# Fusion kernel on one core: the work by rows in a stream of 128-row tiles over two pairs of batches, in place of three 94-row tiles for each pair

## Chip, cores and metric

The kernel runs on one core of a Trainium2 chip. The metric is the device time of one execution in microseconds (us); the less the better. TensorE does the matrix products (PE in the profile, and PEld for its loading of the stationary operand), VectorE is DVE, ScalarE is ACT, GpSimd is POOL, and SyncE (SP) issues every DMA of the kernel from one queue that runs in order (SPq).

## What is computed

Sixty-four batches of 141 rows by 512 columns are built from 64 rows of a state-space kernel (made from `x` and small matrices in a stage of its own) and 77 rows of text. Then come one attention layer and one linear layer, each on a normalised copy and each added to its input:

```python
h = _L0_tok_ref(L0_tok_A, L0_tok_B, x, L0_tok_log_dt, 512)      # 64 x 64 x 512
h = jnp.concatenate([h, txt], axis=1)                           # 64 x 141 x 512
h = h + _L0_attn_ref(_layernorm(h, axis=-1), L0_attn_w_qkv, L0_attn_b_qkv, L0_attn_w_out, L0_attn_b_out)
h = h + _L0_ffn_ref(_layernorm(h, axis=-1), L0_ffn_weight, L0_ffn_bias)
```

The attention has 32 query heads of 16 in 8 groups and softmax over 141 keys. The weights of the linear layer are rounded to -1, 0 or 1 times one scale. To keep precision with f16 products, an operand is held as two f16 pieces, a high one and the rest ("lo"), so one product of two such operands takes three matmuls.

## The kernel before

The first 460 us make the 64 rows of every batch (`state_space_kernel`) and write them to `kernel_tokens` in memory. Everything after is `blocks`, which goes over 32 pairs of batches. One pair has 282 rows.

Two kinds of work alternate. The **work by rows** goes over tiles of `TILE` = 94 rows, `NT` = 3 to a pair: `LOAD` of the rows, statistics (`LN1S`, `LN1`), normalising (`LN1Y`), splitting into pieces (`LN1P`, on ACT and POOL), transposing (`T1`, 8 transposes and a copy by VectorE to `normed_t`); after attention the output projection in two halves (`Oa`, `O`, 12 matmuls of 512 columns, line 979), evacuation with `RELOAD`ed rows and bias (`BO`), a second normalisation (`LN2S` to `LN2P`), `T2`, the linear layer (`F`, 8 matmuls of 512 columns, line 989), `BF` and `STORE`. The **work by batches and pairs** is untouched by the change: `QK` and `V` (projections, lines 950 and 968), `SPILL` and `QKLOAD` (queries and keys through memory into `q_stack` and `k_stack`, 9 DMAs), `S` (scores, maximum per row taken by VectorE), `MP` and `MT` (the maxima cut into pieces and transposed, line 1019), `MMOVE` (two DMAs of them into `q_stack`), `E` (scores transposed, exponential on ACT; the first two of a batch, line 1036, need `MMOVE`), `PV` (lines 1053, 1060), and the chain `SUMS`, `SLOAD`, `RECIP`, `SSTORE`, `BCAST`, `OYM`, `OUT`, which divides by the row sums and makes `attn_out_t`.

What each engine does in which order is written by hand in the table `ORDER`: one list for an engine, repeated every pair, in which `KIND.k.b@off` stands for tile or unit k of batch b of the pair `off` pairs ahead. The loops are unrolled. Engines meet by semaphores alone; each buffer of the work by rows holds one pair, so a buffer of tile k comes free for tile k of the next pair. `normed_t` is single, `attn_out_t` double. Two PSUM banks (`p_gen`) serve T1, T2, QK, V, O, F and MT in turn; before each use TensorE waits for the evacuation of the bank's last user (`free_bank`). The DMAs of a pair are 60: 11 for LOAD, 11 for RELOAD and 6 for STORE among them. A run of rows is cut in two where its length is no multiple of 16 (`even_runs`).

## Time and profile before

| | |
|---|---|
| median of 3 runs | 2036.31 us (2033.9 to 2039.08) |
| the profiled execution's own time | 2034.6 us |
| its span | 2032.8 us |
| mean granted TensorE clock | 0.971 of full speed |

The profile is a page of that one execution and answers on its trace. Its numbers are those of one run whose time lies 1.7 us under the median. A row of groups gives line, engine, operation, output and inputs, shapes and count, then busy time and the mean of one in ns, then the idle time before. Matmuls overlap, so the mean of one is longer than the busy time it adds; how long TensorE is taken by a step is read from the chain in order of time, where a piece ends as the next begins.

### The profile page before, as it was taken

How to read it: one execution, taken by the hardware profiler on the slowest of the kernel's cores; microseconds unless marked ns; L12 is line 12 of the kernel's file. 1: busy time of each engine (PE TensorE's matmuls, PEld its weight loads, DVE VectorE, ACT ScalarE, POOL GpSimd, SP SyncE). 2: the span in 40 equal slices, each digit the busy share in tenths (PEclk: the TensorE clock that was granted, in tenths of full speed). 3: DMA queues.
4: the chain of work that ended last, by engine and by line, in shares of the span. 5: the costliest groups of instructions: out<-in, count | busy, mean ns of one | idle time of the engine just before them, and what ended most of it. 6: DMA issues, size and time to landing. Idle time of an engine off the chain costs nothing.

```text
span 2032.8 us, 51708 instructions
## 1 busy us (share of the span) xinstructions
PE 1902.0 (94%) x19488; PEld 1384.4 (68%) x19488; DVE 1499.1 (74%) x3353; ACT 1069.5 (53%) x2362; POOL 914.9 (45%) x1055
## 2 busy tenths in 40 slices
PE   5999999994589999999999999999999999999996
PEld 5999999984456666666666666666666666666553
DVE  5555555572657888888888888888888888888754
ACT  2444333441256566655665566656655666556551
POOL 6000000101225566555566565556655655556545
PEclk8999999997799999999999999999999999999897
DMA  3100111101645555665555556655555556655521
GB/s 111 35 25 24 32 36 36 36 21 50 94 75 98 114 119 110 116 111 106 103 111 115 119 110 110 111 112 104 107 116 117 107 109 114 111 106 106 100 61 50
DMA packets 133866, 180.26 MB, mean 89 GB/s; under 512 B 39954, under 2 KB 71826, under 8 KB 133458
## 3 DMA queue, kind: packets, MB, share of 16 engines
q1 hardware_dynamic: 133652, 177.40, 43.8%
q8 instruction: 135, 2.21, 0.5%
q14 instruction: 79, 0.65, 0.1%
HBM read 114.58 MB, written 52.32 MB: 82 GB/s over the span
## 4 chain that ended last, share of the span: by engine, by line
PE 51%; SPq 10%; DMA 9%; issue 3%; DVE 1%; POOL 1%; ACT 1%; ACTq 0%; POOLq 0%; DVEq 0%
PE p_gen L950 10%; PE p_gen L979 7%; PE p_gen L989 7%; DMA q_stack<-zero_rows 6%; PE p_scores L1013 5%; PE p_scores_t L1031 5%; PE p_attn_even L1060 3%; PE p_gen L968 3%; PE p_attn_even L1053 3%; PE p_gen L941 2%; DMA row_sums<-attn_odd 2%; PE p_attn_odd L1053 2%; SPq L904 2%; PE p_scores L1010 2%; SPq L858 2%
## 5 line engine op out<-in xcount | busy, mean ns | idle before, releaser
L1090 ACT ACTIVATE probs_t<-p_scores_t,f_exp 128x282 f32<-128x282 f32 x1152 | 537.7, 496 | 359.4 <-PE p_scores_t L1031 315.2
L1264 DVE TENSOR_REDUCE row_max<-p_scores 128x3 f32<-128x423 f32 (+1 forms) x896 | 493.7, 569 | 118.9 <-PE p_scores L1013 107.9
L979 PE MATMUL p_gen<-wo_t,attn_out_t 128*94 128x512 f16 x1152 | 277.8, 379 | 0.0
L1031 PE MATMUL p_scores_t<-q_stack,k_stack 96*128 96x282 f16 x1024 | 262.8, 289 | 6.7 <-ACT probs_t L1090 5.5
L950 PE MATMUL p_gen<-normed_t,wq_t 128*128 128x282 f16 x1920 | 262.8, 287 | 1.5 <-DVE normed_t L1216 0.7
L1013 PE MATMUL p_scores<-k_stack,q_stack 96*128 96x141 f16 x2048 | 217.7, 228 | 26.1 <-DMA q_stack<-zero_rows 21.7
L1126 POOL TENSOR_TENSOR ln_rstd<-ln_var_eps,minus_half 94x3 f32<-94x3 f32 x64 | 55.3, 864 | 390.4 <-DVE ln_var_eps L1198 387.5
L950 PEld LDWEIGHTS p_gen<-normed_t,wq_t 128*128 128x128 f16 x1920 | 183.1, 98 | 47.1 <-DVE normed_t L1216 0.9
L1013 PEld LDWEIGHTS p_scores<-k_stack,q_stack 96*128 96x128 f16 x2048 | 158.7, 99 | 76.4 <-DMA q_stack<-zero_rows 25.1
L979 PEld LDWEIGHTS p_gen<-wo_t,attn_out_t 128*94 128x94 f16 x1152 | 136.8, 123 | 77.9 <-issue 0.4
L989 PE MATMUL p_gen<-wf_t,normed_t 128*94 128x512 f16 x768 | 184.8, 385 | 0.0
L1130 POOL TENSOR_TENSOR normed_pieces<-h_rows,normed_pieces 94x512 f16<-94x512 f32 x96 | 110.1, 1160 | 155.3 <-ACT normed_pieces L1097 155.3
L334 PE MATMUL s_pq<-step_krylov,step_t 128*128 128x129 f32 (+6 forms) x896 | 175.2, 289 | 0.0
L1031 PEld LDWEIGHTS p_scores_t<-q_stack,k_stack 96*128 96x128 f16 x1024 | 95.1, 98 | 111.1 <-ACT probs_t L1090 36.3
L1147 POOL TENSOR_TENSOR qk_pieces<-qk_f,qk_pieces 128x282 f16<-128x282 f32 x160 | 111.9, 706 | 107.2 <-DVE qk_pieces L1229 107.2
L203 POOL TENSOR_TENSOR a_raw<-a_raw,half_steps 128x512 f32<-128x512 f32 x16 | 16.7, 1042 | 311.8 <-DVE m_back L359 307.9
L1075 ACT ACTIVATE qk_f<-p_gen,bq,f_qkv 128x282 f32<-128x282 f32 x160 | 93.5, 584 | 118.1 <-PE p_gen L950 118.1
L333 PE MATMUL s_pa<-step_t,step_krylov 128*128 128x128 f32 x768 | 148.4, 275 | 0.3
L941 PE MATMUL p_gen<-ident,normed_pieces 94*128 94x94 f16 x1536 | 100.6, 212 | 46.9 <-POOL normed_pieces L1130 22.7
L509 DVE COPY step_krylov<-s_pq 128x512 f32<-128x512 f32 x112 | 77.3, 690 | 85.3 <-PE s_pq L334 84.3
L1164 POOL TENSOR_TENSOR attn_even<-attn_even,row_sums_spread 128x282 f32<-128x282 f32 x128 | 102.5, 812 | 79.5 <-DMA row_sums_spread<-row_sums_inverse 79.2
L334 PEld LDWEIGHTS s_pq<-step_krylov,step_t 128*128 128x128 f32 x896 | 137.0, 192 | 0.0
(158 smaller groups left out, 3857.6 us busy)
## 6 DMA issues: line engine op xcount, KB each, us to landing
q_stack<-stack_scratch SPq DMA_DIRECT2D x128, 282.0 KB
...
k_stack<-stack_scratch SPq DMA_DIRECT2D x128, 70.5 KB
...
```

The source lines that it names most:

```text
L333: pe.matmul(pa[c][:, h, :], nx[c][:, h, 0:P], dt_[c][:, h, :], start=True, stop=True)
L334: ins = pe.matmul(pq[c][:, h, 0:P + n], dt_[c][:, h, :], nx[c][:, h, 0:P + n], start=True, stop=True)
L941: ins = pe.transpose(gen16(kind, k)[:, TILE * j:TILE * j + TILE], xp[w][:, k, j // KB, P * (j % KB):P * (j % KB) + P], T.ident16[0:TILE, 0 ...
L950: ins = pe.matmul(gen[bank_of(kind, k)][:, 0:2 * S], T.wq[:, lw, f, k, :], xt[1][:, lx, f, :], start=(n == 0), stop=(n == 3 * KB - 1))
L979: ins = pe.matmul(gen[bank_of("O", k)][0:TILE, :], ot[p.par][:, lo_, r, TILE * k:TILE * k + TILE], T.wo[:, lw, r, :], start=(r == 0 and n ...
L989: ins = pe.matmul(gen[bank_of(kind, k)][0:TILE, :], xt[2][:, lx, f, TILE * k:TILE * k + TILE], T.wf[:, f, :], start=(n == 0), stop=(n == 2 ...
L1013: ins = pe.matmul(dst, lhs, ks[0:MROWS, g, S * b:S * b + S], start=True, stop=True)
L1031: ins = pe.matmul(pst[k % 2][:, 0:2 * S], T.ks[p.par][0:MROWS, g, S * b:S * b + P], T.qs[p.par][0:MROWS, g, c0:c0 + 2 * S], start=True, st ...
L1090: act.activation(pt[b][:, g, 2 * S * h:2 * S * h + 2 * S], pst[k % 2][:, 0:2 * S], ACT.Exp, scale=T.f_exp[:, 0:1]).then_inc(e_exp, 1)
L1130: pool.tensor_tensor(xp[w][:, k, 1, :], normed(w, k, p), xp[w][:, k, 0, :], ALU.subtract).then_inc(lo_ready[w], 1)
L1147: pool.tensor_tensor(view(1), y, view(0), ALU.subtract).then_inc(q_lo, 1)
L1264: dve.tensor_reduce(mx[:].rearrange("p r g -> p (r g)")[:, j0:j0 + n], psc[k % 2][:, 0:S * n].rearrange("p (j t) -> p j t", j=n), AX.X, AL ...
```

## The change

One tile has 128 rows and the tiles run on over two pairs, 564 rows: four full tiles and one of 52, 5 in place of 6 for two pairs, 80 in place of 96 in all. The buffers by rows become rings of three tiles, and each tile has its own loads, statistics, stores and waits, with semaphores for each ring place. `LN1` and `LN2` are done for every tile (80 times each, on one column) instead of once for a pair (32 times each, on three). `normed_t` of the first norm and `attn_out_t` are single buffers of 564 columns, `normed_t` of the second a ring of two tiles. The lists of `ORDER` now repeat every two pairs, and a tile's offset counts tiles. The order of all engines is new.

```diff
-TILE = 94
-NT = 2 * S // TILE
+TILE = 128
+QUAD = 4 * S
+NT = -(-QUAD // TILE)
+TILES = B // 4 * NT
+RING = 3
...
+class Tile:
+
+
+    def __init__(self, n):
+        self.n, self.slot, self.quad, self.k = n, n % RING, n // NT, n % NT
+        self.t0 = TILE * self.k
+        self.rows = min(TILE, QUAD - self.t0)
+        self.cols = slice(self.t0, self.t0 + self.rows)
...
+    def last_batch(self):
+
+        return 4 * self.quad + (self.t0 + self.rows - 1) // S + 1
+
+    def last_pair(self):
+
+        return 2 * self.quad + (self.t0 + self.rows - 1) // (2 * S) + 1
...
-        LOAD.0.0@3 BCAST.0.1@-1 RELOAD.0.0@-1 SUMS.0.0@0 SPILL.0.0@2 STORE.0.0@-2 SLOAD.0.0@0 STORE.1.0@-2
...
+        MMOVE.0.0@1 STORE.0.0@-5 QKLOAD.0.0@2 STORE.0.0@-4 SSTORE.0.0@0 SUMS.0.1@0 LOAD.0.0@10 LOAD.0.0@11 BCAST.0.0@0
...
-        S.13.0@1 PV1.0.0@0 E.4.1@0 T2.2.0@-2 E.5.1@0 F.0.0@-2 E.6.1@0 E.7.1@0 S.0.1@1 F.1.0@-2 E.8.1@0 E.9.1@0 F.2.0@-2 S.1.1@1
...
+        QK.4.0@2 E.2.1@0 S.9.0@1 E.3.1@0 S.10.0@1 PV1a.0.0@0 S.11.0@1 PV1b.0.0@0 S.12.0@1 PV1.0.0@0 S.13.0@1 E.4.1@0 T2.0.0@-5
+        S.0.1@1 E.5.1@0 T2.0.0@-4 E.6.1@0 S.1.1@1 E.7.1@0 F.0.0@-5 E.8.1@0 S.2.1@1 E.9.1@0 F.0.0@-4 E.10.1@0 S.3.1@1 S.4.1@1
...
+def program(engine):
+
+    steps = ORDER[engine]
+    reach = [off // PER_SLOT.get(kind, 2) for kind, k, b, off in steps]
+    for slot in range(-max(reach) - 1, B // 4 - min(reach) + 1):
+        for kind, k, b, off in steps:
+            at = PER_SLOT.get(kind, 2) * slot + off
+            if 0 <= at < (TILES if kind in TILE_KINDS else PAIRS):
+                yield kind, k, b, at
...
-H_EDGES = sorted({0, TK, S, S + TK, 2 * S} | {TILE * i for i in range(NT + 1)})
-H_RUNS = [run for a, z in zip(H_EDGES, H_EDGES[1:]) for run in even_runs(a, z)]
-STORE_RUNS = even_runs(0, TILE)
+H_EDGES = sorted({S * i + t for i in range(4) for t in (0, TK)} | {TILE * i for i in range(NT)} | {QUAD})
+H_RUNS = [[run for a, z in zip(H_EDGES, H_EDGES[1:]) if a // TILE == k for run in even_runs(a, z)] for k in range(NT)]
+STORE_RUNS = [even_runs(0, Tile(k).rows) for k in range(NT)]
+
+
+def transfers(runs, n):
+
+    return sum(len(runs[m % NT]) for m in range(n % RING, n + 1, RING))
...
-        hx = sb("h_rows", [TILE, NT, D], F32)
-        hr = sb("h_again", [TILE, NT, D], F32)
...
-        xp = {w: sb(f"normed_pieces{w}", [TILE, NT, 2, D], F16) for w in (1, 2)}
-        xt = {w: sb(f"normed_t{w}", [P, 2, KB, 2 * S], F16) for w in (1, 2)}
...
+        hx = sb("h_rows", [TILE, RING, D], F32)
+        hr = sb("h_again", [TILE, RING, D], F32)
...
+        xp = {w: sb(f"normed_pieces{w}", [TILE, RING, 2, D], F16) for w in (1, 2)}
+        xt1 = sb("normed_t1", [P, 2, KB, QUAD], F16)
+        xt2 = sb("normed_t2", [P, 2, 2, KB, TILE], F16)
...
-        ot = [sb(f"attn_out_t{i}", [P, 2, R, 2 * S], F16) for i in range(2)]
+        ot = sb("attn_out_t", [P, 2, R, QUAD], F16)
...
-                            if not p.first():
-                                sp.wait_ge(lo_ready[1], p.at(NT))
+                            if p.n >= RING:
+                                sp.wait_ge(lo_ready[1], p.n - RING + 1)
                             for dst, src in h_parts(hx, p):
-                                sp.dma_start(dst, src).then_inc(h_loaded, 16)
+                                sp.dma_start(dst, src).then_inc(h_loaded[p.slot], 16)
...
+                            sp.wait_ge(taken["F"], p.n + 1)
+                            dst = out.rearrange("(q b) t d -> q (b t) d", b=4)[p.quad]
+                            for a, z in STORE_RUNS[p.k]:
+                                sp.dma_start(dst[p.t0 + a:p.t0 + z, :], h2[a:z, p.slot, :]).then_inc(out_stored[p.slot], 16)
+
...
-                            pe.wait_ge(taken["T1"], p.at(NT, NT))
-                            free_bank(p, kind, k)
+                            pe.wait_ge(taken["T1"], tiles_of(p))
...
-                                pe.wait_ge(o_hi, p.at(4, 4))
-                                pe.wait_ge(o_lo, p.at(4, 4))
-                                free_bank(p, "O", k)
+                                pe.wait_ge(o_hi, 2 * p.last_batch())
+                                pe.wait_ge(o_lo, 2 * p.last_batch())
+                                free_bank("O", p.n)
                             for r in (range(0, R // 2) if kind == "Oa" else range(R // 2, R)):
                                 for n, (lo_, lw) in enumerate(((0, 0), (0, 1), (1, 0))):
-                                    ins = pe.matmul(gen[bank_of("O", k)][0:TILE, :], ot[p.par][:, lo_, r, TILE * k:TILE * k + TILE],
+                                    ins = pe.matmul(gen_of("O", p.n)[0:p.rows, :], ot[:, lo_, r, p.cols],
                                                     T.wo[:, lw, r, :], start=(r == 0 and n == 0), stop=(r == R - 1 and n == 2))
                             if kind == "O":
...
-                            pe.wait_ge(taken["T2"], p.at(NT, k + 1))
-                            free_bank(p, kind, k)
+                            pe.wait_ge(taken["T2"], p.n + 1)
...
-                                    ins = pe.matmul(gen[bank_of(kind, k)][0:TILE, :], xt[2][:, lx, f, TILE * k:TILE * k + TILE],
+                                    ins = pe.matmul(gen_of(kind, p.n)[0:p.rows, :], xt2[:, p.n % 2, lx, f, 0:p.rows],
...
-                            if not (p.turn is None and p.off < 2) and b == 0 and k == 0:
-                                act.wait_ge(done["O"], p.at(NT, -NT))
-                            act.copy(ot[p.par][:, 0, 2 * k:2 * k + 2, S * b:S * b + S],
+                            c0 = 2 * S * p.par + S * b
+                            if not p.early() and k == 0:
+                                act.wait_ge(done["O"], NT * (p.off // 2 - 1) + (c0 + S - 1) // TILE + 1)
+                            act.copy(ot[:, 0, 2 * k:2 * k + 2, c0:c0 + S],
...
-                            pool.wait_ge(ln_ve[w], p.at(1, 1))
-                            pool.tensor_tensor(rs[w][:], ve[w][:], T.minus_half[0:TILE, 0:NT], ALU.pow).then_inc(ln_rs[w], 1)
+                            pool.wait_ge(ln_ve[w], p.n + 1)
+                            pool.tensor_tensor(rs[w][0:p.rows, p.slot:p.slot + 1], ve[w][0:p.rows, p.slot:p.slot + 1], T.minus_half[0:p.rows, 0:1],
+                                               ALU.pow).then_inc(ln_rs[w], 1)
...
-                            dve.wait_ge(ln_step[w], p.at(2, 1))
-
-                            dve.sem_inc(ln_gate[w], 1)
-                            for t in range(NT):
-                                ins = dve.bn_aggr(mv[w][:, t, :], st[w][:, t, :])
-                            ins.then_inc(ln_step[w], 1)
-                            dve.wait_ge(ln_step[w], p.at(2, 2))
-
-                            dve.tensor_scalar(ve[w][:], mv[w][:, :, 1], EPS, LN_SCALE ** -2, ALU.add, ALU.mult).then_inc(ln_ve[w], 1)
+                            dve.wait_ge(ln_stats[w], p.n + 1)
+                            dve.bn_aggr(mv[w][0:p.rows, p.slot, :], st[w][0:p.rows, p.slot, :]).then_inc(ln_mean[w], 1)
+                            dve.wait_ge(ln_mean[w], p.n + 1)
+
+                            dve.tensor_scalar(ve[w][0:p.rows, p.slot:p.slot + 1], mv[w][0:p.rows, p.slot, 1:2], EPS, LN_SCALE ** -2,
+                                              ALU.add, ALU.mult).then_inc(ln_ve[w], 1)
                         elif kind in ("LN1Y", "LN2Y"):
                             w = int(kind[2])
...
+                            if w == 1:
+
+                                if p.quad > 0:
+                                    seen = Pair(p.last_pair() - 3)
+                                    dve.wait_ge(done["QK"], seen.at(R + 1, R + 1))
+                                    dve.wait_ge(done["V"], seen.at(2, 2))
+                                dst = xt1[:, :, :, p.cols]
+                            else:
+                                if p.n >= 2:
+                                    dve.wait_ge(done["F"], p.n - 1)
+                                dst = xt2[:, p.n % 2, :, :, 0:p.rows]
+                            dve.tensor_copy(dst, src).then_inc(taken[kind], 1)
```

For two pairs SyncE now issues 106 DMAs instead of 120: LOAD 18 for 22, RELOAD 18 for 22, STORE 6 for 12.

**TensorE, between the second transposes and the linear layer.** `normed_pieces` to `p_gen` are the 8 transposes of T2, `wf_t` the 8 matmuls of F, `p_scores` is S and `p_scores_t` is E. Before:

```order
L941 MATMUL p_gen<-ident,normed_pieces 128x94 x8
L1031 MATMUL p_scores_t<-q_stack,k_stack 128x282
L989 MATMUL p_gen<-wf_t,normed_t 94x512 x8
L1031 MATMUL p_scores_t<-q_stack,k_stack 128x282 x2
L1013 MATMUL p_scores<-k_stack,q_stack 128x141 x3
L989 MATMUL p_gen<-wf_t,normed_t 94x512 x8
L1031 MATMUL p_scores_t<-q_stack,k_stack 128x282 x2
L989 MATMUL p_gen<-wf_t,normed_t 94x512 x8
L1013 MATMUL p_scores<-k_stack,q_stack 128x141 x3
L1019 MATMUL p_gen<-ident,row_max_pieces 16x128 x5
```

After:

```order
L1002 MATMUL p_gen<-ident,normed_pieces 128x128 x8
L1076 MATMUL p_scores<-k_stack,q_stack 128x141 x3
L1094 MATMUL p_scores_t<-q_stack,k_stack 128x282
L1002 MATMUL p_gen<-ident,normed_pieces 128x128 x8
L1094 MATMUL p_scores_t<-q_stack,k_stack 128x282
L1076 MATMUL p_scores<-k_stack,q_stack 128x141 x3
L1094 MATMUL p_scores_t<-q_stack,k_stack 128x282
L1052 MATMUL p_gen<-wf_t,normed_t 128x512 x8
L1094 MATMUL p_scores_t<-q_stack,k_stack 128x282
L1076 MATMUL p_scores<-k_stack,q_stack 128x141 x3
L1094 MATMUL p_scores_t<-q_stack,k_stack 128x282
L1052 MATMUL p_gen<-wf_t,normed_t 128x512 x8
```

Before, F starts when all three T2 of the pair are done, and the first F is two steps behind the last T2 but uses the first. After, two tiles go through together, and the first F has six short steps between itself and its T2.

**TensorE, the steps ahead of a batch's first E.** These are the last steps between a batch's MT and the E that needs its moved maxima (`k_stack_rem`). Before:

```order
L1031 MATMUL p_scores_t<-q_stack,k_stack 128x282
L968 MATMUL p_gen<-wq_t,normed_t 128x128 x12
L968 MATMUL p_gen<-wq_t,x_rem 128x128 x12
L1031 MATMUL p_scores_t<-q_stack,k_stack 128x282
L979 MATMUL p_gen<-wo_t,attn_out_t 94x512 x6
L1031 MATMUL p_scores_t<-q_stack,k_stack 128x282 x2
L1013 MATMUL p_scores<-k_stack,q_stack 128x141 x6
L979 MATMUL p_gen<-wo_t,attn_out_t 94x512 x6
L1036 MATMUL p_scores_t<-q_stack,k_stack_rem 32x282 x16
```

After, at the shortest of the four places of this kind in two pairs:

```order
L1094 MATMUL p_scores_t<-q_stack,k_stack 128x282
L1031 MATMUL p_gen<-wq_t,normed_t 128x128 x12
L1031 MATMUL p_gen<-wq_t,x_rem 128x128 x12
L1094 MATMUL p_scores_t<-q_stack,k_stack 128x282
L1076 MATMUL p_scores<-k_stack,q_stack 128x141 x6
L1042 MATMUL p_gen<-wo_t,attn_out_t 128x512 x6
L1076 MATMUL p_scores<-k_stack,q_stack 128x141 x3
L1099 MATMUL p_scores_t<-q_stack,k_stack_rem 32x282 x16
```

One half of an O (`wo_t`) stands here instead of two, and fewer S and E.

**SyncE's queue, loading rows.** `h_rows` is LOAD; `row_sums_spread` is BCAST. Before, eleven DMAs of a pair stand together (ten shown):

```order
L858 DMA h_rows<-in_txt 16x512
L858 DMA h_rows<-in_txt 14x512
L858 DMA h_rows<-in_txt 32x512
L858 DMA h_rows<-in_txt 15x512
L858 DMA h_rows<-kernel_tokens 32x512
L858 DMA h_rows<-kernel_tokens 15x512
L858 DMA h_rows<-kernel_tokens 16x512
L858 DMA h_rows<-kernel_tokens 1x512
L858 DMA h_rows<-in_txt 64x512
L858 DMA h_rows<-in_txt 13x512
L914 DMA row_sums_spread<-row_sums_inverse 128x1x564
```

After, the same for two tiles:

```order
L919 DMA h_rows<-kernel_tokens 64x512
L919 DMA h_rows<-in_txt 64x512
L919 DMA h_rows<-in_txt 13x512
L919 DMA h_rows<-kernel_tokens 64x512
L919 DMA h_rows<-in_txt 48x512
L919 DMA h_rows<-in_txt 3x512
L975 DMA row_sums_spread<-row_sums_inverse 128x1x564
```

The loads are split by tiles and stand at more places of the queue, each behind a wait of its own.

## Rows read from the trace of the kernel before

**Rows 1.** The page: busy time by engine, and the shares of the chain that ended last.

```profile
PE 1902.0 (94%) x19488; PEld 1384.4 (68%) x19488; DVE 1499.1 (74%) x3353; ACT 1069.5 (53%) x2362; POOL 914.9 (45%) x1055
...
PE 51%; SPq 10%; DMA 9%; issue 3%; DVE 1%; POOL 1%; ACT 1%; ACTq 0%; POOLq 0%; DVEq 0%
```

**Rows 2.** Windows: length, busy PE PEld DVE ACT POOL (x instructions), clock, DMA share, GB/s.

```profile
640.00:1900.00 1260.00, 1243.87 (x13833) 823.71 (x13832) 1072.41 (x2302) 762.58 (x1693) 738.79 (x864) 1.00 0.57 111
460.00:640.00 180.00, 123.93 (x1322) 86.48 (x1322) 92.42 (x222) 72.69 (x151) 47.99 (x63) 0.82 0.44 80
1900.00:2033.00 133.00, 108.20 (x858) 60.40 (x856) 68.64 (x134) 50.79 (x119) 61.55 (x65) 0.86 0.30 64
```

**Rows 3.** TensorE in order of time (start us, us): the transposes of the maxima.

```profile
714.06 0.45 PE L1019 MATMUL p_gen<-ident,row_max_pieces 128*16 128x128 f16 x5
...
1804.56 0.45 PE L1019 MATMUL p_gen<-ident,row_max_pieces 128*16 128x128 f16 x5
```

**Rows 4.** Chain in order of time (start us, us), around 1700 us.

```profile
1678.71 12.54 DMA q_stack<-zero_rows
...
1706.53 0.34 PE p_gen L941 x8
1706.86 0.12 PE p_scores_t L1031
...
1709.14 1.73 PE p_gen L989 x8
...
1712.84 0.19 PE p_scores L1013 x3
...
1720.03 1.29 PE p_gen L979 x6
```

**Rows 5.** Groups by shape: the row steps on VectorE, GpSimd and ScalarE.

```profile
L1138 POOL TENSOR_TENSOR h_again<-h_again,bo 94x512 f32<-94x512 f32 x96 | 125.6, 1322 | 0.0
...
L1130 POOL TENSOR_TENSOR normed_pieces<-h_rows,normed_pieces 94x512 f16<-94x512 f32 x96 | 110.1, 1160 | 155.3 <-ACT normed_pieces L1097 155.3
...
L1216 DVE COPY normed_t<-p_gen 128x752 f16<-128x752 f16 x192 | 103.2, 538 | 25.8 <-PE p_gen L941 22.9
...
L1204 DVE TENSOR_SCALAR h_rows<-h_rows,ln_mean_var,ln_rstd 94x512 f32<-94x512 f32 x96 | 93.5, 976 | 2.0 <-POOL ln_rstd L1126 2.0
...
L1249 DVE SCALAR_TENSOR_TENSOR h_after_attention<-p_gen,f_out,h_again 94x512 f32<-94x512 f32 x96 | 71.7, 747 | 61.1 <-PE p_gen L979 61.1
L1254 DVE SCALAR_TENSOR_TENSOR h_after_attention<-p_gen,f_ffn,h_after_attention 94x512 f32<-94x512 f32 x96 | 71.1, 741 | 49.7 <-PE p_gen L989 47.3 <-POOL h_after_attention L1135 2.3
...
L1185 DVE BATCH_NORM_STATS2 ln_stats<-h_rows 94x6 f32<-94x512 f32 x96 | 64.9, 679 | 24.6 <-DMA h_rows<-in_txt 24.6
...
L1097 ACT CAST normed_pieces<-h_rows 94x512 f16<-94x512 f32 x96 | 58.5, 612 | 22.2 <-DVE h_rows L1204 22.1
...
L1126 POOL TENSOR_TENSOR ln_rstd<-ln_var_eps,minus_half 94x3 f32<-94x3 f32 x64 | 55.3, 864 | 390.4 <-DVE ln_var_eps L1198 387.5
...
L1198 DVE TENSOR_SCALAR ln_var_eps<-ln_mean_var 94x3 f32<-94x3 f32 x64 | 15.3, 239 | 2.2
```

**Rows 6.** Waits between 640 and 1900 us: us in total, times, longest.

```profile
PE p_scores L1013 <- DMA q_stack<-zero_rows: 9.3, 10, 1.6
```

**Rows 7.** Issues of SyncE's queue in order of time (start us, us).

```profile
1807.96 1.39 SPq L886 DMA_DIRECT2D q_stack<-row_max_t  x2
...
1833.35 1.90 SPq L858 DMA_DIRECT2D h_rows<-in_txt  x4
```

**Rows 8.** TensorE in order of time, 1812 us.

```profile
1812.86 0.42 PE L1036 MATMUL p_scores_t<-q_stack,k_stack_rem 96*32 96x282 f16 x8
```

**Rows 9.** VectorE near the end, in order of time (start us, us).

```profile
2013.20 0.75 DVE L1249 SCALAR_TENSOR_TENSOR h_after_attention<-p_gen,f_out,h_again 94x512 f32<-94x512 f32 x1 [1.12 <-PE p_gen L979]
...
2029.40 0.75 DVE L1254 SCALAR_TENSOR_TENSOR h_after_attention<-p_gen,f_ffn,h_after_attention 94x512 f32<-94x512 f32 x1 [0.98 <-PE p_gen L989]
```

**Rows 10.** Chain in order of time (start us, us): the first projection.

```profile
495.11 9.89 PE p_gen L950 x60
```

More of the change, by code:

```diff
@@ L679 @@
 PSUM_USERS = ("T1", "T2", "QK", "F", "V", "O", "MT")
-PER_PAIR = {"T1": NT, "T2": NT, "QK": R + 1, "F": NT, "V": 2, "O": NT, "MT": 2}
-USES = [(kind if kind != "Oa" else "O", k if kind != "MT" else b, off) for kind, k, b, off in ORDER["PE"]
-        if kind in PSUM_USERS and kind != "O" or kind == "Oa"]
-def use_of(kind, k):
-    return next(i for i, u in enumerate(USES) if u[0] == kind and u[1] == k)
-def bank_of(kind, k):
-    return use_of(kind, k) % 2
-def bank_before(pair, kind, k):
-    at = use_of(kind, k)
-    slot = pair.plus(-USES[at][2])
-    for back in range(4):
-        uses = [(i, u) for i, u in enumerate(USES) if i % 2 == at % 2 and (back > 0 or i < at)]
-        for i, u in reversed(uses):
-            before = slot.plus(u[2] - back)
-            if before.real():
-                return u[0], u[1], before
-    return None
+PER_PAIR = {"QK": R + 1, "V": 2, "MT": 2}
@@ L706, in rem_group, with bank_plan @@
+def bank_plan():
+    bank, before, last, n = {}, {}, [None, None], 0
+    for kind, k, b, at in program("PE"):
+        if kind == "O" or kind not in PSUM_USERS and kind != "Oa":
+            continue
+        use = ("O" if kind == "Oa" else kind, use_number(kind, k, b, at))
+        bank[use], before[use] = n % 2, last[n % 2]
+        last[n % 2], n = use, n + 1
+    return bank, before
+BANK, BEFORE = bank_plan()
 def rem_group(j, s):
```

317 lines of the change are left out of this document (167 added, 150 removed).

## The prediction

> **What bounds the kernel now.** I read the page first. Busy shares over the whole span [rows 1] say TensorE 94%, VectorE 74%, ScalarE 53%, GpSimd 45%, but that is a mean over three stages, so the next view is the busy time by stretch [rows 2]. From 640 to 1900 us TensorE is busy 1243.87 of 1260 us at a granted clock of 1.00, the upper of its two levels (2.4 GHz), VectorE 1072.41 (85%), ScalarE 61%, GpSimd 59%. TensorE stands still for 16.1 us in all there. From 460 to 640 (the pipeline fills) it stands still 56 us at a clock of 0.82, from 1900 to the end 25 us at 0.86. The reader is to see that the middle is TensorE's: two thirds of the run in which nothing but its work sets the pace.
>
> The period of the middle comes from a step that each pair has twice in the same place: TensorE's transposes of the maxima stand at 714.06 and, 24 pairs later, at 1804.56 [rows 3], which gives 45.44 us for a pair, 27.7 pairs in the 1260 us, and 0.58 us of standing still for a pair. The largest named part of that is S waiting for `q_stack`, 9.3 us in 10 waits [rows 6].
>
> The chain that ended last puts only 51% on TensorE and 19% on SyncE's queue and DMAs [rows 1]. That looks like another bound, but the chain follows one path backwards, and in the same hundred microseconds TensorE is full; the 12.54 us that `q_stack` takes to land [rows 4] runs beside other work of TensorE and shows as a wait of 1.6 us at most [rows 6]. I take TensorE's own time as the currency and SyncE's path as a rival.
>
> **The change part by part.**
>
> *TensorE, O and F.* A matmul costs by its columns, however many rows it makes: E makes 128 rows from 282 columns in 0.12 us, 0.43 ns a column, and F 94 rows from 8 x 512 in 1.73 us, 0.42 ns [rows 4]. So what counts is tiles: 96 before, 80 after. One O is two halves of 1.29 us, one F 1.73 us [rows 4], so a tile less is 2.58 + 1.73 = 4.31 us. Sixteen tiles less are **69.0 us**, 4.31 in the 90.9 us of two pairs. Nothing lies over this time in the middle, so it leaves the path in full. In the fill and the drain some of it lies beside waits; the drain has matmuls at the lower clock, which cost more. I let these two offset each other.
>
> The trace gives 1.73 us for 8 such matmuls, 216 ns each. The Trainium skill (TensorE: Matmul & The Clock Gate, Back-to-back issue gap) gives about 131 ns for one of 512 columns in a sustained stream, against 216 ns for an isolated one; by that the 320 matmuls less would be worth an estimated 42 us and the time would be near 1994. The row speaks for the longer figure, and a stream is just what it shows.
>
> *TensorE, T1 and T2.* Two pairs have 6 x 8 x 94 = 4512 columns before and 4 x 8 x 128 + 8 x 52 = 4512 after. At 0.34 us for 8 x 94 [rows 4] six cost 2.04 us. After: the same, or 2.19 if 52 columns cost what 94 do, 2.4 us in the run. I take 0.
>
> *VectorE.* A tile less saves 0.976 twice (normalising), 0.747, 0.741 and 0.679 twice (statistics), 4.80 us [rows 5], 77 us for sixteen. The copy to `normed_t` handles the same elements, fewer times. The variance step goes from 64 to 160 at up to 0.239 us [rows 5], at most 23 us more, less than nothing on one column being impossible. Net some 55 to 60 us, 1.8 for a pair: 85% of a pair's time before and after. It stays beside TensorE.
>
> *GpSimd and ScalarE.* GpSimd saves 1.32 (bias), about as much for the second bias, and 1.16 twice [rows 5], 5.0 us a tile, 80 us; the power step goes from 64 to 160, on one column instead of three. A full 0.864 each [rows 5] would add 83 us, a third of it add nothing much (0.288 x 160 - 55 = -9). Either way GpSimd stays near 59%. ScalarE saves 1.2 us a tile. All hidden, by engines with 40% free; the cover is thin only in the waits of the next part.
>
> *SyncE.* Fourteen DMA issues fewer for two pairs, at 1.90 us for four [rows 7]: 6.6 us more air in the queue. But the loads, reloads and stores are now 15 steps in two pairs, each with a wait of its own, where there were 10. Behind such a wait stand QKLOAD (for S), MMOVE (for E) and the row-sum chain (for O). Each of these has to come in time.
>
> *The new order, where it got tighter.* Two places. First, ahead of a batch's first E. Before, MT starts at 1804.56 and ends by 1805.0 [rows 3], MMOVE is issued from 1807.96 to 1809.35 [rows 7], and E follows at 1812.86 [rows 8]: 7.9 us of other TensorE work in between. At the shortest of the four places after, one half of O, one S and one E less stand there, 1.29 + 0.19 + 0.12 us [rows 4], so 6.3 us are left. From MT's end to the last issue it took 4.35 us, so 1.9 us remain for landing. Price: nothing to 1.6 us in two pairs. Second, T2 to F: after, S, E, T2, E, S, E stand between, 3 x 0.12 + 2 x 0.19 + 0.34 x 128/94 = 1.2 us [rows 4], and in it VectorE's copy must be made (0.538 us for 752 elements [rows 5], about 0.7 for 1024). It fits if VectorE is free at once and fails by up to a score maximum (0.6 us) if not. There are three such places and one of 1.0 us between T1 and QK in two pairs. I take 0.4 us for two pairs in all, 6 us for the run, between -18 (all of today's 0.58 gone) and +35 (0.6 x 4 places, less a little). The value is near the low end because such waits today are small: F and O have no listed wait.
>
> *Fill and drain.* The first projection starts at 495.11 [rows 10], after all three tiles of a pair; with tiles alone the first three reach it about a tile's work on VectorE earlier, 2 us. In the drain three tiles go as one block: last O taken at 2013.20, last F at 2029.40 [rows 9], 16.2 us. With each tile on its own, the last needs its own 0.747 + 0.68 + 0.4 + 0.86 + 0.98 + 0.61 + 1.2 + 1 + 0.6 us, transposes and copy at the end included, 7.1 us, and then two F, 3.5 us and up to twice that at the lower clock level (1.2 GHz): 12 us. I take -4 and -2, with 15 either way for an order that could fit worse here.
>
> **Sum**, against the profiled execution's own 2034.6 us: - 69.0 - 6 + 6 = 1965.6. That execution lies 1.7 us under the median of 2036.31, so for a median I say **1967 us**.
>
> **Rivals.**
>
> *1. TensorE's time is gained but SyncE's chain takes half of it back.* For: 19% of the last chain, and the wait for `q_stack` exists today [rows 1, 6]; QKLOAD's nine issues and 12.54 us of landing do not shrink with the tiles. Against: the queue has 6.6 us more air. Half of 69 is 35: **2001 us**. A matmul that is worth less than its row would end here too.
>
> *2. VectorE is late at the four tight places*, the upper bound above: 4 x 0.6 x 16 = 38 us, **2005 us**. For: 85% busy. Against: the copy needs 0.7 of 1.0 to 1.2 us.
>
> *3. Slower than before: a ring wait blocks SyncE's queue ahead of MMOVE and QKLOAD.* RELOAD of a tile waits until GpSimd has split the tile three back. If that split is late, E and S wait behind it. It cancels the gain when TensorE loses 4.3 us in two pairs, since that is what it gains. Two such waits of 3 us a time cost 6 x 16 = 96 us: 1967 + 96 = **2063 us**. Against: GpSimd is 59% busy, and a place of the ring comes round after three tiles, about 52 us, where a pair's buffer came round after 45.
>
> *4. The new order wastes the fill or drain:* 15 us more, 1982, inside the first case's range.
>
> **How the numbers follow.** The forecast with its own range, 1950 to 1985, has 0.71. Rival 1 has 0.10, rival 2 0.09, rival 3 0.05. The rest, 0.05, is split between under 1950 and odd cases of no change. The range of 8 in 10 is 1950 to 2003: the first case and half of the two at 2001 and 2005. Faster by over 0.3% has 0.92 (0.3%, 6 us, is about what a measurement of this kernel can tell from no change), within it 0.02, slower 0.06.
>
> **What would show it.** Two pairs should take 86.6 to 87.5 us between like transposes of the maxima, against 90.9. TensorE should stay at 98% or more of the middle, at a clock of 1.00, with 960 matmuls in O and 640 in F at 216 ns apart. VectorE should have some 1440 us of busy time, GpSimd between 820 and 920. Waits of the middle: S for `q_stack` under 15 us, E for moved maxima under 20, F for `normed_t` under 10. A period near 90 us with full loads on TensorE would show the currency wrong; a period of 88 to 90 with one wait above 25 us would be rival 1 or 2, by its releaser (DMA or VectorE). I am wrong most plainly if SyncE shows waits for GpSimd (RELOAD, LOAD) far above today's and TensorE's busy share falls under 95%.

## The result, and the profile after

The changed kernel takes **2025.19 us** (median of 6 runs, 2014.56 to 2028.44), the kernel before 2035.11 beside it (6 runs): a ratio of 0.9938, 95% interval 0.9908 to 0.9967. It is faster by 0.6%. I had forecast 1967 and a range of 1950 to 2003; the time lies 58 us above the forecast and 22 us above the range. A second comparison of the same two kernels gave 2017.24 against 2036.69, ratio 0.989 [0.9853, 0.9927].

The profiled execution is the fastest of its runs, 2014.56 us, 10.6 under their median, with a span of 2012.8 and a mean granted clock of 0.962; so its rows show the loss rather too small. The page after, which answers to [rows 1]:

```profile
PE 1844.0 (92%) x18912; PEld 1311.3 (65%) x18912; DVE 1443.8 (72%) x3289; ACT 1062.3 (53%) x2330; POOL 862.4 (43%) x1087
...
PE 59%; DVE 6%; issue 5%; DMA 3%; SPq 2%; ACT 1%; POOL 0%; DVEq 0%; POOLq 0%; ACTq 0%
```

TensorE has 58 us less to do, as wished, VectorE 55, GpSimd 52. SyncE's queue and the DMAs have nearly gone from the last chain (19% to 5%), and VectorE has come into it with 6%, "issue" with 5%. The window of the middle, which answers to [rows 2] (length, busy PE PEld DVE ACT POOL, clock, DMA share, GB/s):

```profile
640.00:1880.00 1240.00, 1180.91 (x13116) 750.99 (x13116) 1010.96 (x2210) 745.46 (x1640) 680.16 (x872) 0.98 0.56 110
```

In the middle TensorE stands still for 59 us of 1240 where it was 16 of 1260 (it is busy 95.2% of the time, where I had forecast 98 or more), and the clock is 0.98 instead of 1.00. The period answers to [rows 3]:

```profile
659.52 0.45 PE L1082 MATMUL p_gen<-ident,row_max_pieces 128*16 128x128 f16 x5
...
1659.69 0.45 PE L1082 MATMUL p_gen<-ident,row_max_pieces 128*16 128x128 f16 x5
```

Eleven times two pairs lie between these rows: 90.92 us, against 90.88 before. **In the steady part nothing was gained at all.** The 20 us of the span come from the ends: the first projection starts at 494.32 (495.11 in [rows 10]), and from the last PV to the end it takes 45.1 us instead of 50.2; the other 14 us lie where the stream begins and ends and the waits below don't arise: from 1820.90 to 1906.08 two pairs take 85.18 us.

The waits of TensorE between 640 and 1880, which answer to [rows 6] (us in total, times, longest):

```profile
PE p_gen L1002 <- DVE h_after_attention L1319: 34.5, 13, 2.9
PE p_scores L1076 <- DVE row_max L1329: 21.1, 27, 1.3
```

Two waits have come, and both name VectorE; that for `q_stack` has gone. The long one of each kind, 2.9 and 1.3 us, comes once in two pairs. The first is the eight transposes of T2 of the 52-row tile, which need the PSUM bank of the F before them. VectorE and GpSimd around one such place, with the waiting step, in order of time:

```profile
1700.20 0.20 DVE L1336 TENSOR_SCALAR row_max_pieces<-row_max 128x40 f16<-128x40 f32 x1
1700.37 0.68 POOL L1238 TENSOR_TENSOR attn_out_t<-attn_even,attn_out_t 128x282 f16<-128x282 f32 x1
1700.42 3.35 DVE L1338 SCALAR_TENSOR_TENSOR row_max_pieces<-row_max,row_max_pieces 128x40 f16<-128x40 f32 x1
1701.01 1.26 POOL L1202 TENSOR_TENSOR h_after_attention<-h_after_attention,bf 128x512 f32<-128x512 f32 x1
...
1702.22 0.76 POOL L1225 COPY k_stack_rem<-k_stack 96x64 f16<-96x64 f16 x4
1702.95 0.77 POOL L1232 TENSOR_TENSOR attn_even<-attn_even,row_sums_spread 128x282 f32<-128x282 f32 x1
1703.70 0.68 DVE L1252 BATCH_NORM_STATS2 ln_stats<-h_rows 128x6 f32<-128x512 f32 x1
1704.31 0.57 DVE L1329 TENSOR_REDUCE row_max<-p_scores 128x3 f32<-128x423 f32 x1
1704.80 0.73 DVE L1319 SCALAR_TENSOR_TENSOR h_after_attention<-p_gen,f_ffn,h_after_attention 128x512 f32<-128x512 f32 x1
...
1705.68 0.36 PE L1002 MATMUL p_gen<-ident,normed_pieces 52*128 52x52 f16 x8 [2.88 <-DVE h_after_attention L1319]
```

The reader is to see the third row. It is the second step of MP, 40 elements in each of 128 partitions, and it stands for 3.35 us. It starts 0.05 us after GpSimd has begun OUT1, and ends 0.05 us after GpSimd has ended the fourth step of a row without a gap: OUT1, BF, KREM, OYM0, 1700.37 to 1703.72. KREM is four instructions, so the row has seven. I call an operation of VectorE held when it stands much longer than the shortest of its shape while GpSimd works. Behind it on VectorE stand the statistics, a score maximum and the evacuation of F; TensorE waits 2.88 us for the last. The chain of that stretch shows the same (start us, us):

```profile
1700.42 0.04 DVE row_max_pieces L1338
1700.46 3.24 issue
1703.70 0.14 DVE ln_stats L1252
```

"Issue" is time in which nothing that the profile knows held the engine. The groups, after, which answer to [rows 5]:

```profile
L1293 DVE CAST qk_pieces<-qk_f 128x282 f16<-128x282 f32 x160 | 82.0, 512 | 8.8 <-ACT qk_f L1138 8.8
...
L1338 DVE SCALAR_TENSOR_TENSOR row_max_pieces<-row_max,row_max_pieces 128x40 f16<-128x40 f32 x64 | 72.0, 1126 | 2.2
L1191 POOL TENSOR_TENSOR ln_rstd<-ln_var_eps,minus_half 128x1 f32<-128x1 f32 x128 | 71.2, 556 | 361.3 <-DVE ln_var_eps L1259 361.2
L1264 DVE TENSOR_SCALAR h_rows<-h_rows,ln_mean_var,ln_rstd 128x512 f32<-128x512 f32 x64 | 50.5, 789 | 0.3 <-POOL ln_rstd L1191 0.2
L1313 DVE SCALAR_TENSOR_TENSOR h_after_attention<-p_gen,f_out,h_again 128x512 f32<-128x512 f32 x64 | 48.1, 751 | 44.4 <-PE p_gen L1042 44.4
```

An operation by rows costs by tiles, as forecast: O's evacuation is 751 ns for 128 rows and was 747 for 94. The step of MP has a mean of 1126 ns. In two pairs its four durations are 1.24, 0.68, 3.35 and 0.20 us. Before, it took 0.20 in most places and never above 1.00. The operations of the same kind that take one operand from PSUM, the evacuations of O and F, take 0.73 to 0.75 us in all 160 cases, whatever GpSimd does.

The second wait has the same form. The copy of a query block to f16 (`QKP`, L1293) stands 2.37 us while GpSimd runs a power step, a QKP part and a split of `normed_pieces`, the last ending at 1695.44, and the next score maximum is late for S:

```profile
1693.13 0.54 POOL L1191 TENSOR_TENSOR ln_rstd<-ln_var_eps,minus_half 52x1 f32<-52x1 f32 x1
1693.23 2.37 DVE L1293 CAST qk_pieces<-qk_f 128x282 f16<-128x282 f32 x1
1693.65 0.68 POOL L1215 TENSOR_TENSOR qk_pieces<-qk_f,qk_pieces 128x282 f16<-128x282 f32 x1
1694.29 1.15 POOL L1196 TENSOR_TENSOR normed_pieces<-h_again,normed_pieces 128x512 f16<-128x512 f32 x1
1695.52 0.58 DVE L1329 TENSOR_REDUCE row_max<-p_scores 128x3 f32<-128x423 f32 x1
```

The steps of SyncE and E that my rivals rested on, answering to [rows 7, 8]: MT at 1706.38, MMOVE issued from 1707.41 to 1708.80, E at 1715.38, no wait.

```profile
1707.41 1.39 SPq L947 DMA_DIRECT2D q_stack<-row_max_t  x2
```

### The profile page after: what moved, and what is told of

Same layout as the page of the kernel before. It is cut to its first block, busy times and chain, and to the rows that moved or that the text cites. A ratio compares the mean times of both kernels' runs of the same rounds, so it can differ in the third digit from the quotient of the medians.

```text
span 2012.8 us, 50197 instructions
## 1 busy us (share of the span) xinstructions
PE 1844.0 (92%) x18912; PEld 1311.3 (65%) x18912; DVE 1443.8 (72%) x3289; ACT 1062.3 (53%) x2330; POOL 862.4 (43%) x1087
## 4 chain that ended last, share of the span: by engine, by line
PE 59%; DVE 6%; issue 5%; DMA 3%; SPq 2%; ACT 1%; POOL 0%; DVEq 0%; POOLq 0%; ACTq 0%
PE p_gen L1011 10%; PE p_gen L1042 10%; PE p_scores_t L1094 6%; PE p_scores L1076 6%; PE p_gen L1052 5%; PE p_attn_even L1123 4%; PE p_gen L1031 4%; PE p_attn_even L1116 4%; DMA q_stack<-zero_rows 3%; PE p_attn_odd L1116 3%; PE p_gen L1002 2%; DVE row_max L1329 2%; PE p_scores L1073 2%; PE p_scores_t L1099 2%; DVE qk_pieces L1293 2%
## 5 line engine op out<-in xcount | busy, mean ns | idle before, releaser
L1094 PE MATMUL p_scores_t<-q_stack,k_stack 96*128 96x282 f16 x1024 | 270.6, 291 | 7.7 <-ACT probs_t L1154 6.2
L1076 PE MATMUL p_scores<-k_stack,q_stack 96*128 96x141 f16 x2048 | 225.3, 229 | 45.6 <-DVE row_max L1329 25.7
L1191 POOL TENSOR_TENSOR ln_rstd<-ln_var_eps,minus_half 128x1 f32<-128x1 f32 (+1 forms) x160 | 88.6, 554 | 414.1 <-DVE ln_var_eps L1259 414.0
L1042 PE MATMUL p_gen<-wo_t,attn_out_t 128*128 128x512 f16 (+1 forms) x960 | 232.4, 379 | 1.0 <-issue 1.0
L1215 POOL TENSOR_TENSOR qk_pieces<-qk_f,qk_pieces 128x282 f16<-128x282 f32 x160 | 119.0, 743 | 184.4 <-DVE qk_pieces L1293 184.4
L1052 PE MATMUL p_gen<-wf_t,normed_t 128*128 128x512 f16 (+1 forms) x640 | 167.2, 409 | 4.7 <-DVE normed_t L1281 4.7
L1002 PE MATMUL p_gen<-ident,normed_pieces 128*128 128x128 f16 (+1 forms) x1280 | 94.3, 217 | 66.4 <-DVE h_after_attention L1319 34.5
L1238 POOL TENSOR_TENSOR attn_out_t<-attn_even,attn_out_t 128x282 f16<-128x282 f32 x128 | 90.6, 713 | 134.6 <-ACT attn_out_t L1179 134.5
L1042 PEld LDWEIGHTS p_gen<-wo_t,attn_out_t 128*128 128x128 f16 (+1 forms) x960 | 90.0, 98 | 88.2 <-issue 5.8
L1002 PEld LDWEIGHTS p_gen<-ident,normed_pieces 128*128 128x128 f16 (+1 forms) x1280 | 78.4, 99 | 84.4 <-issue 76.6
```

Of the source, the lines that this page charges most:

```text
L1002: ins = pe.transpose(gen16(kind, p.n)[:, TILE * j:TILE * j + p.rows], xp[w][0:p.rows, p.slot, j // KB, P * (j % KB):P * (j % KB) + P], T.i ...
L1042: ins = pe.matmul(gen_of("O", p.n)[0:p.rows, :], ot[:, lo_, r, p.cols], T.wo[:, lw, r, :], start=(r == 0 and n == 0), stop=(r == R - 1 and ...
L1052: ins = pe.matmul(gen_of(kind, p.n)[0:p.rows, :], xt2[:, p.n % 2, lx, f, 0:p.rows], T.wf[:, f, :], start=(n == 0), stop=(n == 2 * KB - 1))
L1076: ins = pe.matmul(dst, lhs, ks[0:MROWS, g, S * b:S * b + S], start=True, stop=True)
L1094: ins = pe.matmul(pst[k % 2][:, 0:2 * S], T.ks[p.par][0:MROWS, g, S * b:S * b + P], T.qs[p.par][0:MROWS, g, c0:c0 + 2 * S], start=True, st ...
L1215: pool.tensor_tensor(view(1), y, view(0), ALU.subtract).then_inc(q_lo, 1)
```

## The experiments

**The theory**, A: an operation of VectorE that reads two operands from SBUF (MP's second step, `mx` and `mp`), or the copy and normalising forms that were seen long, is held until the row of GpSimd's operations has a gap. The new order put MP's second step just behind the start of a long row. The rival, B: the new order is too tight at these places, whatever an operation takes (F's evacuation stands too late in VectorE's list); or whatever VectorE runs beside GpSimd is slowed. The expectations of kernels 1 to 4 call them theory 1 and theory 2. Seven runs follow. All are the changed kernel but for the lines shown, except that kernel 5 starts from kernel 4. Kernels 1 to 4 ran on one chip and kernels 5 to 7 on another; the kernel before took 2036.94 us on the first and 2036.69 on the second, so their times can be compared. The changed kernel has two medians, 2025.19 from the first comparison and 2017.24 from run 7, and gains against it are given from both where it matters.

**1. A gap in GpSimd's row.** GpSimd waits for MP ahead of BF, so OUT1 is the only operation MP can meet. Nothing is removed, and a wait is added.

```diff
-LN1.0.0@10 OUT1.0.0@0 BF.0.0@-2 KREM.0.0@2 OYM0.0.1@0
+LN1.0.0@10 OUT1.0.0@0 MPW.0.0@2 BF.0.0@-2 KREM.0.0@2 OYM0.0.1@0
...
+                        elif kind == "MPW":
+                            pool.wait_ge(mp_step, p.at(4, 2 * b + 2))
```

> The changed kernel, with one wait added on GpSimd: ahead of the second bias (BF) that stands in front of KREM and OYM, GpSimd waits until VectorE has done MP of the same two pairs, so GpSimd's row of back-to-back operations has a gap there. Theory 1 (VectorE's second step of MP cannot read while GpSimd's operations follow one another without a gap, and TensorE then waits for the evacuation of F queued behind MP): the 3.35 us MP falls to 0.7 us, the wait of 2.88 us on TensorE and the lower clock after it go, two pairs take 86.5 to 87.5 us instead of 90.9, and the time is 1955 to 1970. Theory 2 (the new order puts F's evacuation too late on VectorE, whatever MP costs): MP is short, but TensorE still waits 2 us or more at the same transposes, and the time stays at 2010 to 2030.

Measured: **1964.71 us** (1961.27 to 1968.79; before 2036.94), ratio 0.9639 [0.9613, 0.9665]. The held step at that place and the waiting T2, 13 times in the middle alike:

```profile
1660.63 0.68 DVE L1340 SCALAR_TENSOR_TENSOR row_max_pieces<-row_max,row_max_pieces 128x40 f16<-128x40 f32 x1
...
1663.21 0.36 PE L1002 MATMUL p_gen<-ident,normed_pieces 52*128 52x52 f16 x8 [0.20 <-DVE h_after_attention L1321]
```

A wait more makes the kernel 52 to 60 us faster (from 2017.24 or 2025.19). VectorE's list is the same, so it was not too tight.

**2. The gap one step later**, between BF and KREM: MP can meet OUT1 and BF.

```diff
-OUT1.0.0@0 BF.0.0@-2 KREM.0.0@2
+OUT1.0.0@0 BF.0.0@-2 MPW.0.0@2 KREM.0.0@2
```

> As e1_gap_before_bf, but GpSimd's wait for MP stands one operation later, ahead of KREM, after the BF of 1.26 us. Theory 1: MP now ends with that BF and takes 1.9 us, and TensorE's wait falls from 2.88 to about 1.4 us. If a hold has its own fixed length and does not follow GpSimd's row, MP stays at 3.35 or falls to 0.2. Theory 2: TensorE's wait does not follow MP's length.

```profile
1670.49 1.89 DVE L1340 SCALAR_TENSOR_TENSOR row_max_pieces<-row_max,row_max_pieces 128x40 f16<-128x40 f32 x1
...
1674.29 0.36 PE L1002 MATMUL p_gen<-ident,normed_pieces 52*128 52x52 f16 x8 [1.42 <-DVE h_after_attention L1321]
```

Measured: 1981.22 us (one run, so no interval). At this place the hold is as long as GpSimd's row is: 0.68 us with one step, 1.89 with two, 3.35 with four, and TensorE waits 0.20, 1.42 and 2.88 us. In kernels 1 and 2 this is so in all 13 places of the middle, in the changed kernel in 11 of 13.

**3. F's evacuation ahead of MP in VectorE's list**: the repair that theory B would choose.

```diff
-T2.0.0@-3 S.13.0@2 MP.0.0@2 LN1S.0.0@11 S.0.1@2 F.0.0@-3
+T2.0.0@-3 S.13.0@2 LN1S.0.0@11 F.0.0@-3 MP.0.0@2 S.0.1@2
```

> The changed kernel with nothing taken from the hold: on VectorE alone F's evacuation (with the statistics ahead of it) is moved in front of MP, S.0 behind it. Theory 1: MP is still held, but only for what is left of GpSimd's row (1.0 to 1.5 us, since it starts at about 1702.4 where it started at 1700.4), TensorE's wait for the bank goes, and two pairs take 87 to 88.5 us, time 1965 to 1985. Theory 2: the same gain. The two agree here; what tells them apart is e1, and this run shows how much the place of MP in the queue matters. If S.0, which now waits behind MP, becomes the bound, TensorE waits for the row maximum instead, 1 to 2 us.

Measured: 1990.41 us (1988.07 to 1993.57), ratio 0.9772 [0.9745, 0.98], 5 us above what I expected under either theory. MP is held 1.03 us, to the end of the same row. The wait of T2 has gone, and S waits for row maxima instead (waits of TensorE, 640 to 1880):

```profile
PE p_scores L1076 <- DVE row_max L1329: 40.5, 42, 1.7
PE p_gen L1082 <- DVE normed_t L1281: 2.9, 14, 0.2
```

It helps half as much as the gap: what is queued behind the held step has changed, and the hold is still there.

**4. QKP.3 ahead of LN2P in GpSimd's list**, meant for the second wait: the VectorE copy of that block then meets no long split.

```diff
-QKP.2.0@3 LN2P.0.0@-2 QKP.3.0@3 BO.0.0@0
+QKP.2.0@3 QKP.3.0@3 LN2P.0.0@-2 BO.0.0@0
```

> The changed kernel with two neighbours swapped on GpSimd: its QKP.3 (which waits for VectorE's QKP.3) stands ahead of LN2P, so GpSimd stops for VectorE there. Theory 1: VectorE's copy of 2.37 us falls to about 1.1 us, the wait of 1.30 us of TensorE's S for the row maximum goes, two pairs take 89.6 us instead of 90.9, 20 us less in all, if the 2.88 us place stays as it is: 1998 to 2010. If the order is too tight in itself, S waits as before: 2015 to 2030.

Measured: **1952.43 us** (1943.7 to 1955.12), ratio 0.9575 [0.9539, 0.9611], far more than I had expected (1998 to 2010). The holds of 3.35 and 2.37 us are gone; the second step of MP takes 0.55 us there, and no copy of a query block takes more than 1.26:

```profile
1645.22 0.20 DVE L1336 TENSOR_SCALAR row_max_pieces<-row_max 128x40 f16<-128x40 f32 x1
1645.45 0.55 DVE L1338 SCALAR_TENSOR_TENSOR row_max_pieces<-row_max,row_max_pieces 128x40 f16<-128x40 f32 x1
1645.77 0.54 POOL L1191 TENSOR_TENSOR ln_rstd<-ln_var_eps,minus_half 128x1 f32<-128x1 f32 x1
...
1646.28 0.68 POOL L1238 TENSOR_TENSOR attn_out_t<-attn_even,attn_out_t 128x282 f16<-128x282 f32 x1
```

With the first hold away, VectorE comes to MP earlier against GpSimd's list. It is held only to the end of the split before (1645.80), gets through while the power step stands on one column, ends at 1646.00, and the row that held it begins at 1646.28. In the changed kernel the two started 0.05 us apart in the other order. The same is seen once in two pairs in the changed kernel, where MP's second step starts at 1635.71, 0.08 us into a power step, and takes 0.20. TensorE is busy 1224.17 of the 1240 us. This is the fastest version of the study.

**5. The same hold, put back into the fast version.** In kernel 4, GpSimd's power step moves from ahead of OUT1 to behind KREM. No work and no wait is added.

```diff
-LN1.0.0@10 OUT1.0.0@0 BF.0.0@-2 KREM.0.0@2 OYM0.0.1@0
+OUT1.0.0@0 BF.0.0@-2 KREM.0.0@2 LN1.0.0@10 OYM0.0.1@0
```

> The fast version (QKP.3 ahead of LN2P, 1952) with one step of GpSimd moved, so that a hold comes back: the power step of the first norm (LN1, 0.54 us) goes from ahead of OUT1, BF and KREM to behind them. GpSimd then runs LN2P, OUT1, BF and KREM in a row without a gap, from 1644.65 to about 1648.5 on the scale of the fast version's trace, and MP's second step falls due at 1645.45. Nothing is added or taken away, and TensorE's order is the same. Theory A (held until a gap in the row): the second step takes about 3.1 us again, TensorE waits 2.5 to 2.9 us at the T2 of the 52-row tile, a period of two pairs grows from 86.4 to 89 to 91, and the time is 1995 (1980 to 2015). Theory B (the fast version is fast for another reason, such as QKP coming earlier): the time stays within 1945 to 1960.

Measured: 1986.24 us (1985.23 to 1993.01; before 2036.69), ratio 0.9763 [0.974, 0.9786].

```profile
1671.73 2.28 DVE L1338 SCALAR_TENSOR_TENSOR row_max_pieces<-row_max,row_max_pieces 128x40 f16<-128x40 f32 x1
1672.05 0.68 POOL L1238 TENSOR_TENSOR attn_out_t<-attn_even,attn_out_t 128x282 f16<-128x282 f32 x1
1672.69 1.27 POOL L1202 TENSOR_TENSOR h_after_attention<-h_after_attention,bf 128x512 f32<-128x512 f32 x1
...
1673.90 0.76 POOL L1225 COPY k_stack_rem<-k_stack 96x64 f16<-96x64 f16 x4
...
1675.92 0.36 PE L1002 MATMUL p_gen<-ident,normed_pieces 52*128 52x52 f16 x8 [1.80 <-DVE h_after_attention L1319]
```

The hold is back with 34 us, so it is the hold that costs the time: TensorE waits 1.80 us in 13 places where kernel 4 has 0.08, 22 us, and the linear layers behind ten of them are 9 us longer (see the clock below), 32 of the 34. The length is not what theory A says, 2.28 us instead of 3.1: the step began under the split before OUT1, stood through two ends of operations, and got through as BF ended (1673.96), though KREM follows at once. In the changed kernel the same pair of operations let it through in 2 of 13 places (holds of 1.89 us).

That is no exception. I had looked at the long holds alone. In the changed kernel MP's second step is held in 43 of its 64 places, and 24 of these holds end where GpSimd's next operation follows at once, 21 of them at the first such end. One of them, which comes once in two pairs:

```profile
1764.94 1.15 POOL L1196 TENSOR_TENSOR normed_pieces<-h_rows,normed_pieces 52x512 f16<-52x512 f32 x1
...
1765.47 0.68 DVE L1338 SCALAR_TENSOR_TENSOR row_max_pieces<-row_max,row_max_pieces 128x40 f16<-128x40 f32 x1
...
1766.06 1.26 POOL L1206 TENSOR_TENSOR h_again<-h_again,bo 52x512 f32<-52x512 f32 x1
```

The step ends at 1766.15, 0.06 us behind the end of the split, with the bias already begun. So theory A is right that GpSimd's operations hold the step, and wrong that the hold lasts until a gap. A hold ends with the end of one of GpSimd's operations; a gap ended every one that reached it. Where no gap came it ended at the first, second or third such end, but the eleven long ones stood through six and ended at the gap behind the seventh. What decides that is open.

**6. MP's second step with one input.** The order of the changed kernel is untouched; the step writes zeros (the low piece of the maxima is left out).

```diff
-dve.scalar_tensor_tensor(mp[:, :, 1, :], mx[:], -1.0 / NEG, mp[:, :, 0, :], ALU.mult, ALU.subtract).then_inc(mp_step, 1)
+dve.tensor_scalar(mp[:, :, 1, :], mx[:], 0.0, None, ALU.mult).then_inc(mp_step, 1)
```

> The changed kernel with one instruction replaced: the second step of MP (row_max_pieces, low piece), which reads two operands from SBUF, becomes an operation of the same output and one input (it writes zeros: the low piece of the maxima is left out). The order of all engines stays. Theory A (an operation of VectorE that reads two SBUF operands is held until GpSimd's row of operations has a gap; one with a single input of this size is not): the step takes 0.2 us everywhere instead of 0.68 in the median and up to 3.35, TensorE's 2.9 us wait at the T2 of the 52-row tile is gone, and the time is that of the run with a gap ahead of BF, 1965 (1955 to 1975). The 2.37 us hold of the QKP copy stays, and with it the 1.3 us wait of S. Theory B (whatever VectorE runs while GpSimd's row goes is slowed): the replaced step still takes over 1 us in that place and the time stays at 2010 to 2025.

```profile
1647.53 0.68 POOL L1238 TENSOR_TENSOR attn_out_t<-attn_even,attn_out_t 128x282 f16<-128x282 f32 x1
1647.60 0.19 DVE L1338 TENSOR_SCALAR row_max_pieces<-row_max 128x40 f16<-128x40 f32 x1
1648.17 1.26 POOL L1202 TENSOR_TENSOR h_after_attention<-h_after_attention,bf 128x512 f32<-128x512 f32 x1
```

Measured: **1956.91 us** (1953.23 to 1960.63; before 2036.69), ratio 0.9612 [0.959, 0.9634]. The step starts 0.07 us behind OUT1, as before, and takes 0.19 us. All 64 take 0.2. So one line of the program, on 40 elements in each partition, cost 60 us (2017.24, run 7, less 1956.91). The 1.3 us waits of S stay here, and this kernel is only 4.5 us slower than kernel 4. The edit changes the operation together with the number of its inputs. That the operation alone is not the cause is seen in the evacuations of O and F: the same operation with one input in PSUM is never held.

**7. The changed kernel again**, on the chip of runs 5 and 6.

> The changed kernel itself, beside the others on the same chip: 2010 to 2028, the 2.9 us wait of TensorE at the T2 of the 52-row tile once in two pairs.

Measured: 2017.24 us (2008.39 to 2025.0). Twelve waits of 2.88 us and one of 1.42 in the middle.

**The clock.** The waits alone do not make up the loss. In the middle of the changed kernel's profiled execution eleven waits of T2 are 2.88 us and two are 1.42, where kernel 1 has 0.20: 32 us. The spans of the two profiled executions differ by 45.7 us (2012.8 and 1967.1). Most of the rest is in the F that follows:

```profile
1795.13 0.36 PE L1002 MATMUL p_gen<-ident,normed_pieces 52*128 52x52 f16 x8 [2.87 <-DVE h_after_attention L1319]
...
1796.34 3.36 PE L1052 MATMUL p_gen<-wf_t,normed_t 128*128 128x512 f16 x8
```

Those eight matmuls take 1.89 us in this view at full speed. The window from 1795 to 1805 has a granted clock of 0.83, that from 1796 to 1800 one of 0.58: TensorE was, for most of this F, at the lower of its two levels (1.2 GHz). Of the 11 waits of 2.88 us in the middle 9 are followed by such an F (2.57 to 3.62 us), 13 us more in all; of the 12 in run 7, 11 are. Of the 13 waits of 1.80 in kernel 5, 10 are (2.67 to 3.15); of the 13 of 1.42 in kernel 2, 3; of the 13 of 0.20 in kernel 1, none. The medians differ by more than these 45.7 us, since the profiled execution of the changed kernel was the fastest of its six.

## Why the prediction was wrong, point by point

**TensorE, O and F: -69 us, right.** It is there as soon as the holds are not: kernel 4 gains 2036.94 - 1952.43 = 84.5 us and kernel 6 2036.69 - 1956.91 = 79.8, the ends included. From its 9th to its 57th MT kernel 4 needs 85.74 us for two pairs and kernel 6 86.46, against 90.88 before, 5.1 and 4.4 us less where I said 4.31. From start to start of the matmuls, O and F take 21.9 us of two pairs in kernel 4 where they took 26.1 before: 4.2 us less for 20 matmuls, so one of 512 columns is worth its 216 ns. By the 131 ns that the Trainium skill (TensorE: Matmul & The Clock Gate, Back-to-back issue gap) gives for a sustained stream the gain would have been an estimated 42 us; no run here agrees. The 0.9 us by which kernel 4 exceeds these 4.2 are 0.6 of waits fewer (0.7 for 1.3) and 0.35 of T1 and T2.

**T1 and T2: 0.** From start to start they take 4.18 us of two pairs in kernel 4 and 4.53 before, 0.35 less. No sign of a price.

**VectorE: the step that failed.** "Net some 55 to 60 us, 1.8 for a pair: 85% of a pair's time before and after. It stays beside TensorE." The sum came out, 1499.1 to 1443.8 is 55.3, but by chance: MP's second step took 52 us more (20.0 to 72.0), for which I had nothing, and normalising some 70 less (187 to about 117) where I had 31. The 0.976 us that I used for normalising was itself partly a hold. Alone it takes 0.53; in the trace of before it goes from 0.43 to 2.40. And I took a sum for a cover. What TensorE waits for is not VectorE's busy share but the moment at which one operation ends, and that depended on what GpSimd ran beside it: the prediction put the effect of GpSimd's operations on VectorE's at nothing, without a reason, and it cost TensorE 2.88 us once in two pairs, and 1.3 more for S. The rows of before that could have told me are these, one step in two neighbouring places:

```profile
1755.09 0.20 DVE L1273 SCALAR_TENSOR_TENSOR row_max_pieces<-row_max,row_max_pieces 128x40 f16<-128x40 f32 x1
...
1800.17 0.85 DVE L1273 SCALAR_TENSOR_TENSOR row_max_pieces<-row_max,row_max_pieces 128x40 f16<-128x40 f32 x1
1800.18 0.79 POOL L1164 TENSOR_TENSOR attn_even<-attn_even,row_sums_spread 128x282 f32<-128x282 f32 x1
```

In the first GpSimd ends an operation at 1755.08 and then stands still. In the second it starts one within 0.01 us, and the step ends 0.05 us after that operation, though the next one follows at once. The new list of GpSimd had OUT1, BF, KREM and OYM0 in a row beside MP: 0.68 + 1.26 + 0.76 + 0.77 = 3.5 us, durations that the trace of before has within a tenth. That sum was the missing term, as an upper bound: no hold of this step before outlasted the second end of an operation, so it could not be read there that VectorE would stand through the whole row.

The trace shows that a step of VectorE with two inputs in SBUF stands until GpSimd has ended up to seven instructions, while a step of the same output with one input does not wait. The Trainium skill (SBUF — State Buffer, SBUF: two separate sides) has a rule beside this: VectorE and GpSimd have one pair of SBUF ports in common, whichever starts first has it "for the whole instruction; the other fully blocks", and VectorE needs it with two SBUF inputs, against an operation of GpSimd that reads SBUF. The runs agree on who blocks whom, and on the many holds that end with the operation running. They differ on the long ones: by the whole instruction no hold at this place would have been longer than 1.26 us, and 3.35 was measured.

**GpSimd: the bound right, "all hidden" wrong.** 862.4 us of busy time is inside the 820 to 920, and the power step on one column of 128 rows takes 556 ns, about midway between the full 864 and a third of it. But GpSimd is not hidden by being 59% busy: it holds VectorE, by up to the length of its rows without a gap.

**SyncE: right.** No wait for it in the middle. From MT's end to E there were 8.5 us at the place shown, and 6.2 at the shortest one in that stretch (1660.14 to 1666.38).

**The tighter places: the wrong places.** I listed four, T2 to F and T1 to QK. None of them shows a wait worth naming in the middle of any run. The place that broke is T2 of the 52-row tile, which needs the bank of the F before it: a release, not a result. I had looked only at what each step produces. Without the holds this part would have cost nothing where I had +6 us: kernel 4's TensorE stands still for 15.8 us of 1240, against 16.1 of 1260 before.

**Fill and drain: -6, right in sum.** -0.8 at the start for my -2, -5.1 at the end for my -4.

**The rivals.** Rival 2 ("VectorE is late at the four tight places", 2005 us, chance 0.09) named the releaser and a wait above 25 us (34.5). It had the wrong place, too short a period (88 to 90 for 90.92), and its unit, 0.6 us for a score maximum ahead, was a fifth of the hold. Rivals 1, 3 and 4 did not occur: no wait for SyncE, no ring that blocked, no waste at the ends. That a wait of TensorE also costs clock stood in none of them.
